# The attention pass of a four-stage image block with its row loop written out on all five engines

**Profile.** How to read it: one execution, slowest core, us unless ns; L and a number is a source line. 1 busy time by engine, 2 the same in 40 slices (tenths; PEclk the granted TensorE clock), 3 DMA queues, 4 the chain that set the end, 5 groups by cost and what they waited for, 6 DMA issues and landing times. The chain is left out here.

```text
span 3740.6 us, 110119 instructions
## 1 busy us (share of the span) xinstructions
PE 3523.9 (94%) x29084; PEld 2824.0 (75%) x29084; DVE 3422.1 (91%) x14326; ACT 3221.0 (86%) x10376; POOL 3029.1 (81%) x3979
## 2 busy tenths in 40 slices
PE   7879999999999999999998798499999999999997
PEld 3458888888888888888886576388888888888886
DVE  8969999999999999999998797499999999999997
ACT  7969999999999999999997664388888888888886
POOL 6758888888888888888887200389999999999996
PEclk9989999999999999999999898699999999999999
DMA  9952222222222222222224599311111111211111
GB/s 294 317 187 75 74 74 75 72 75 78 72 72 81 72 72 78 74 73 77 72 74 151 196 396 418 147 38 56 53 50 55 49 54 50 57 52 51 54 43 32
DMA packets 385158, 386.99 MB, mean 103 GB/s; under 512 B 22832, under 2 KB 322224, under 8 KB 380592
## 3 DMA queue, kind: packets, MB, share of 16 engines
q1 hardware_dynamic: 384944, 384.58, 32.6%
HBM read 214.75 MB, written 169.74 MB: 103 GB/s over the span
## 5 line engine op out<-in xcount | busy, mean ns | idle before, releaser
L698 ACT ACTIVATE prob<-score,least 128x256 f32<-128x256 f32 x2048 | 1018.3, 505 | 0.1
L610 DVE CUSTOM_DVE_ANT_0 score<-psS,bias 128x256 f32<-128x256 f32 x2048 | 743.9, 420 | 47.1 <-PE psS L840 43.6
L1518 ACT ACTIVATE scaled<-psE,gate 128x128 f32<-128x128 f32 x2048 | 572.0, 376 | 118.9 <-PE psE L77 118.5
L767 PE MATMUL psT<-ident,prob 128*128 128x128 f32 x4096 | 574.8, 273 | 0.5 <-ACT probT L732 0.5
L606 DVE COPY probT<-psT 128x512 f32<-128x512 f32 x768 | 517.8, 674 | 1.1 <-PE psT L767 1.1
L75 PE MATMUL psE<-ewh,xh_m 128*128 128x512 f32 x1024 | 453.1, 442 | 37.6 <-DVE acc L1415 30.7
L767 PEld LDWEIGHTS psT<-ident,prob 128*128 128x128 f32 x4096 | 460.7, 140 | 6.1 <-issue 0.9
L1415 DVE SCALAR_TENSOR_TENSOR acc<-psE,gate,acc 128x128 f32<-128x128 f32 x1536 | 417.8, 340 | 0.0
L76 PE MATMUL psE<-ewl,xh_m 128*128 128x512 f32 x1024 | 413.6, 404 | 0.0
L77 PE MATMUL psE<-ewh,xl_m 128*128 128x512 f32 x1024 | 412.1, 402 | 0.0
L698 ACT ACTIVATION_READ_ACCUMULATOR prob<-score,least 128x1 f32 x2048 | 401.2, 196 | 0.0
(11 more groups left out here) (202 smaller groups left out, 10934.9 us busy)
## 6 DMA issues: line engine op xcount, KB each, us to landing
x<-in_x SPq DMA_DIRECT2D x64, 512.0 KB, 4.5
zt_scratch<-zt SPq DMA_DIRECT2D x64, 512.0 KB, 4.3
zT<-zt_scratch SPq DMA_DIRECT2D x256, 128.0 KB, 2.5
x_t<-in_x SPq DMA_DIRECT2D x256, 128.0 KB, 2.4
t_scratch<-t SPq DMA_DIRECT2D x256, 128.0 KB, 1.8
wx_scratch<-wx SPq DMA_DIRECT2D x64, 512.0 KB, 3.5
t1b<-t_scratch SPq DMA_DIRECT2D x64, 512.0 KB, 10.0
wxb<-wx_scratch SPq DMA_DIRECT2D x32, 1024.0 KB, 14.3
```

The lines of the kernel that those rows point to most:

```text
L610: last = dve.tensor_tensor_reduce(out=score[a][:, t, n, :], in0=psS[n][:, t * COLS:(t + 1) * COLS], in1=bias[:, t, n, :], scale=1.0, scala ...
L698: last = act.activation(prob[v][:, t, n, :], score[v][:, t, n, :], ACT.Exp, bias=least[v][:, t, n:n + 1], scale=-1.0, accum_out=total[v][: ...
L767: last = pe.transpose(psT[n % 2][:, j * COLS + t * P:j * COLS + (t + 1) * P], prob[b][:, t, n, j * P:(j + 1) * P], ident[:])
L1518: last = act.activation(scaled[t // WID][:, t % WID, e, :], psE[i][:, 1, e * P:(e + 1) * P], ACT.Identity, scale=gate[u % 2][:, t, 4 + e:5 ...
```

**Old kernel.**

| what | value |
|---|---|
| median of 3 runs | 3749.22 us (3745.02 to 3750.09) |
| profiled execution, its own time | 3742.41 us |
| its span in the profile | 3740.6 us |
| instructions in the profile | 110119 |
| PE / PEld busy | 3523.9 us (94%) / 2824.0 us (75%) |
| DVE, ACT, POOL busy | 3422.1 us (91%), 3221.0 us (86%), 3029.1 us (81%) |
| instruction queues q8 and q14 | 80 packets, 1.31 MB, and 134 packets, 1.10 MB |

**Reference program.**

```python
x = x + _L0_conv_ref(_ln_c(x), ...)          # attention along each of 256 rows
...
def _L0_conv_ref(z, ln_scale, ln_bias, Wq, Wk, Wv, Wb, Wg, Wo):
    H = 4
    C = 32
    ...
    zn = (z - mu) * jax.lax.rsqrt(var + EPS) * ln_scale + ln_bias
    q = (zn @ Wq).reshape(b, n, n, H, C)
    k = (zn @ Wk).reshape(b, n, n, H, C)
    v = (zn @ Wv).reshape(b, n, n, H, C)
    bias = zn @ Wb
    g = jax.nn.sigmoid(zn @ Wg).reshape(b, n, n, H, C)
    scores = jnp.einsum('bijhd,bikhd->bijkh', q, k) * (1.0 / C ** 0.5)
    scores = scores + bias[:, None, :, :, :]
    a = jax.nn.softmax(scores, axis=-2)
    o = jnp.einsum('bijkh,bikhd->bijhd', a, v)
    o = (g * o).reshape(b, n, n, H * C)
    return o @ Wo
...
t = t + _L0_ffn_ref(_ln_t(t), ...)           # begins with Wx = t @ W.T and its mean and variance
```

**Modification.**

`pipeline(...)`, which makes the loop, is replaced in the attention pass on all five engines by a plain Python loop over all steps, so that every step is its own code and every semaphore value and address a constant. The step in which the first part of the next pass's data is loaded was given relative to the loop's end, 248 + 2; it is now given as ROWS - 6, which is the same 250. `pipeline` itself stays for the norm pass, its only other caller.

```diff
-        FIRST, LAST, LOOP0, LOOP1, U = -3, ROWS + 4, 8, 248, 4
+        FIRST, LAST, U = -3, ROWS + 4, 4
         PER_ROW = COLS // SEG
-        WARM_LOAD = LOOP1 + 2
+        WARM_LOAD = ROWS - 6
...
-            pipeline(sp, body, FIRST - 1, LAST, LOOP0, LOOP1, U)
+            for k in range(FIRST - 1, LAST):
+                body(k, k % U)
...
-            pipeline(pool, body, FIRST, LAST, LOOP0, LOOP1, U)
+            for k in range(FIRST, LAST):
+                body(k, k % U)
...
-            pipeline(dve, body, FIRST, LAST, LOOP0, LOOP1, U)
+            for k in range(FIRST, LAST):
+                body(k, k % U)
...
-            pipeline(act, body, FIRST, LAST, LOOP0, LOOP1, U)
+            for k in range(FIRST, LAST):
+                body(k, k % U)
...
-            pipeline(pe, body, FIRST, LAST, LOOP0, LOOP1, U)
+            for k in range(FIRST, LAST):
+                body(k, k % U)
```

**Outcome.** The edit hardly moved the run time (-0.3%).

| | before | written out |
|---|---|---|
| median | 3747.01 us (7 runs, 3745.02 to 3750.09) | 3735.51 us (7 runs, 3732.05 to 3737.73) |
| profiled execution, its own time | 3742.41 us | 3737.21 us |
| its span in the profile | 3740.6 us | 3735.3 us |

The ratio is 0.997, with a 95% interval of 0.996 to 0.998: 11.5 us less. The profiled execution of before took less than the lowest of its timed runs, and that of the written-out kernel a little more than its median, so the two spans lie only 5.3 us apart. The attention pass is therefore compared row by row, not by spans.

What follows compares the result with a forecast made beforehand. No single engine was taken as the limit, but the ring of engines handing rows round. From 3749.2 us, 13.2 us and a few tenths at the loop's entry go, giving 3736 us, 8 times in 10 between 3728 and 3756.

Steps and rivals of the forecast that it cites:

- The size: Attention pass: 60 loop turns lose 0.22 us each, 13.2 us, plus a few tenths at the loop's entry.
- The cause: Attention loop, every engine: removing the branch every four rows, register arithmetic and register-valued waits saves 13.2 us.
- the ring: Attention pass: engines hand each row round, so a short delay on any can move the row, 7.06 us in the loop.
- The rival, late code: Attention rows: some 170 fetched blocks land late behind data, 0.25 us each, adding 42 us, 3778 us; slower given 0.15.

**Why the prediction was right on the time and wrong on the cause.**

**The main cause.** The kernel became 11.5 us faster (ratio 0.997, interval 0.996 to 0.998) since ScalarE's copy of wx (TensorE's product for the pass that follows) no longer gets its start signal through another instruction. In the loop, the register instruction that computes the value of the second wait held the first wait, the one for TensorE's signal. It ran only once the signal had come, and the copy started 0.12 us behind TensorE's end in place of 0.04. Three rows of each turn of four have this delay, and it made two of them 7.10 us long, where a row written out takes 7.01. In the third TensorE's product comes 0.07 us early, and the delay is hidden. With the second wait and its arithmetic moved a few instructions up, and all loops kept, the kernel took 3733.2 us against 3746.5, with 28.02 us for a turn. Written out, but with the signal put through a semaphore count, it took 3759.0 us.

**The size: right.** The prediction read 28.25 us for a turn of the loop and 28.03 us for four rows ahead of it that were already written out, and made 60 x 0.22 = 13.2 us of it, for a time of 3736 us. It measured 3735.5. Such a pair of rows in one trace is a price taken on the chip. Over all rows the mean went from 7.061 to 7.012 us, which is about 11.7 us for 240 rows. That the forecast lies within 1 us of the measured time is in part luck: the gain was 11.5 us where 13.5 were forecast, and it was taken off a median of three runs, 3749.2, that lay 2.2 us above the one of seven.

**The cause: wrong.** The prediction said that the branch, the register arithmetic and the register waits on each of the engines lengthen the ring, and that a short delay on any of them can move the row. The runs show that the loop's cost lay in one place on one engine. With ScalarE alone written out the kernel took 3731.0 us, 15 under before; with ScalarE alone looped 3749.6 us, at ratio 1.0007 (0.9997 to 1.0016), though the other four engines had no loop any more. So the loops of TensorE, VectorE, GpSimd and the transfer queue together cost nothing that can be measured here, and no more does ScalarE's branch, which the kernel with the moved wait still has at 7.00 us a row. A hint was in the trace before: two long rows in a turn that has one branch on each engine.

**TensorE's loop gave something back.** TensorE's transpose of yh waits for ScalarE's copy of vv. Written out, a semaphore instruction holds that wait in every row, and the transpose starts 0.14 us behind the copy's end. In the loop, in one row of each turn, register arithmetic takes the other wait, this one rides on TensorE's own instruction, and the transpose starts after 0.05 us. With ScalarE's delay gone and TensorE looped that row takes 6.94 us, and the mean is 7.000 against 7.012 written out. It is this early row that hid the third delay: with ScalarE alone looped three rows of a turn took 7.09 us, and the time came out 3.1 us above before. Writing all out thus removed three delays a turn on ScalarE and brought one back on TensorE. The traces of six kernels show this turn by turn; no run changed TensorE's wait alone.

**Why ScalarE and why there.** The copy of wx is at a near tie: in the written-out kernel ScalarE is free for it at 1006.75 and TensorE's product is there at 1006.70, so 0.08 us more on the signal shows in full. Register arithmetic whose waits have long been met runs while the engine still works on the instruction before: in the loop the next register instruction ran at 1010.41 us, within the copy of wx from 1010.27 to 1010.65.

The Trainium skill, in "Perfetto Trace Analysis", section "Per-engine timelines", draws this difference: a ScalarE instruction waits for its semaphores in a wait queue behind a sequencer that is already free for the next one, while a sequencer-only instruction holds the sequencer through its wait, its execution and its update, and only then is the next one decoded. By that a wait held by a register instruction puts the decoding of the copy behind the signal; the traces agree with 0.12 us against 0.04.

**The rival, late code: small.** The prediction's way to a slower end was that blocks of code arrive late, 0.25 us each some 170 times. The fetches came about as forecast, 154 packets more on the first queue, and in 1040 us of the former loop 97 packets of one queue and 107 of the other. Of 230 rows seven took 7.05 to 7.09 us in place of 7.01, 0.4 us in all above 7.01, and that these were fetches was not shown. The Trainium skill, in "Runtime: NRT & Kernel Launch", section "Instruction fetch mechanics", says that code is streamed ahead and needn't fit on the engine; the trace agrees, with 0.4 us in the rows that stand out. The same section calls a taken branch to code outside the resident window a stall, and no run here shows one: the loop's stretch before had no instruction packets at all.

**What didn't come from the code.** The first copy of ft starts at 270.77 us after the change and at 269.47 before, and the difference lies in TensorE's clock. Windows of the kernel before, then of the one after (from and to, us, busy us and instructions of PE, PEld, DVE, ACT and POOL, granted clock, DMA share, GB/s):

```profile
262.00:266.00 4.00, 3.25 (x24) 2.85 (x17) 3.51 (x18) 3.26 (x14) 0.90 (x2) 0.73 0.00 2
266.00:270.00 4.00, 3.54 (x47) 3.04 (x46) 1.44 (x7) 3.77 (x15) 3.56 (x5) 1.00 0.00 0
```

```profile
262.00:266.00 4.00, 3.25 (x17) 2.90 (x14) 3.56 (x18) 3.13 (x14) 0.75 (x2) 0.50 0.01 2
266.00:270.00 4.00, 4.00 (x36) 3.49 (x39) 0.69 (x1) 3.05 (x12) 3.56 (x5) 0.60 0.00 0
```

TensorE had been busy for 0.00 us (before) and 0.13 us (after) of the 10 us from 240 to 250, and its clock came back from the lower level (0.50, 1.2 GHz) to the upper one within 262 to 266 us before, and only within 266 to 270 us after. The other kernels of this study lie on the same line: at a granted clock of 0.89 from 262 to 270 us the first copy of ft came at 268.94, at 0.81 at 269.91, at 0.60 at 270.48 and at 0.50 at 271.68. It doesn't go with looped or written out (at 0.89 all engines are looped, at 0.50 all but ScalarE, at 0.81 none), so nothing ties these 1.3 us to the change; but each kernel has one profiled execution only.

**What to carry to other kernels.**

Before a loop is written out for its overhead, compare a turn with rows of the same pipeline that are already written out, then look in which rows of the turn the excess lies: if more rows are long than there are branches, that speaks against the branch. In the order of the instructions look for register arithmetic or semaphore instructions that hold the wait for a signal which comes last, and move the other wait, with its arithmetic, up to where it is long met, so that the late signal is held by the working instruction itself. Here that was worth as much as writing out five engines, with no code added. Do the same in written-out code: as built here, of several waits the one written first stays on the working instruction and the others go to a semaphore instruction ahead of it. TensorE's transpose of yh waits for yh_s first and for the later vg_s second; with the two exchanged every row might take 6.94 us, which by an estimate from 0.07 us a row is some 18 us in 256 rows. No run tried it, and another wait may come to end last.

**What the runs showed of the hardware.**

- A signal held by a register or semaphore instruction ahead of a ScalarE instruction starts the latter 0.12 us after TensorE's end, and 0.04 us when the instruction holds the wait itself. Register arithmetic and a semaphore count cost the same there; two semaphore instructions one behind the other make it 0.17 to 0.18 us.
- On TensorE a transpose that holds the wait for ScalarE's signal itself starts 0.05 us behind ScalarE's end, and 0.14 us when a semaphore instruction ahead of it holds the wait.
- Register-valued waits, register arithmetic and one branch in four rows (28 us) cost nothing measurable where they don't stand behind a late signal: 7.000 us a row with them, and 7.012 without, where TensorE's hand-over is the slower one in every row.
- Fetching written-out code, 2.47 MB in 1040 us or about 17 KB a row of 7 us, beside data at a share of 27% of the DMA engines left the rows at 7.01 us.
